# A decoder layer on one core: the mixer and the attention put into one program per engine

## What was changed

Mixer and attention no longer are two blocks. Each phase returns one function per engine, and one block calls, on every engine, the mixer's and then the attention's. The four double PSUM tiles of the mixer are used by the attention as its eight banks (PU: psX, psN; PZ: psO; PA: psS; PB: psT, psQ). The attention's tiles for the first step lie at a fixed address (`EARLY_AT`) that the mixer doesn't use; its other tiles of that kind go to the second half of `w3`'s room. Three things move:

1. Steps -2 and most of -1 of the attention (raw loads, statistics, scales, rows, gain and shift, transposes, five of eight query pieces) go into the mixer's steps 6 and 7, by the functions in `lead`. The five pieces use the two banks psS alternately; before they used psQ alone. Attention starts at step -1, unit 6 (`step(-1, 1, UNITS - 2)`).
2. What the mixer had left after `acc` of its last step goes between the units of steps -1 and 0, by the functions in `rest`: PZ, `h`, the statistics, `xcz`, `y`, PU and the rows of steps 8 and 9.
3. `weights(0)` is issued after the last raw load, `weights(1)` after the last O product, POOL's constants after unit 4 of step 0. Raw loads also wait for the rows of `xall` that they read (`x1`).

The diff, cut to its core and without the changes of indentation:

```diff
 # mixer_phase, steady
             step(MS - 1, 1, turn=False, front=False)
-            step(MS, 0, turn=False, front=False, back=False)
-            step(MS + 1, 1, turn=False, front=False, back=False, out=False)
 # sync
             sp.wait_ge(s_gain, 16 * len(loads))
+        sp.wait_ge(s_x1, MTT)
+        lead["loads"](sp)
 # tensor, step
+            if not front:
+                lead["values"](pe, s_cr, NC_ * MS)
...
+            if back and front:
+                state_rows(pe, k, front)
+            if out and front:
+                output_rows(pe, k, front)
+            if not front:
+                for i in range(lead["pieces"]):
+                    lead["query"](pe, i, s_dA, MS)
+                output_rows(pe, k)
 # scalar, step
+            if not front:
+                lead["latents"](act)
...
                 if late:
+                normal_rows(act, k)
+            if not turn:
+                lead["rows"](act, k - (MS - 2))
+            if not front:
+                for i in range(lead["pieces"]):
+                    lead["query_turned"](act, i)
 # gpsimd, step
+            if not turn:
+                lead["scales"](pl, k - (MS - 2))
                 if late:
+                row_scales(pl, k)
+            if front and not turn:
+                lead["gain"](pl, s_gain, 16 * len(loads))
 # vector, step
+            if not turn:
+                lead["stats"](dve, k - (MS - 2))
                 if late:
+                row_stats(dve, k)
                 if out:
+                gated(dve, k)
                 if late:
+                row_moments(dve, k)
+            if not front:
+                lead["latents_low"](dve)
...
+            if out and front:
+                summed(dve, k)
+            if back and front:
+                gate_rows(dve, k, par)
 # back_phase
+    def first_query(pe, i, s_dA, read):
+        if i == 0:
+            pe.wait_ge(s_ll, 1)
+            pe.wait_ge(s_dA, read)
+        at_least(pe, s_q, i - 1)
+        query(pe, psS[i % 2], 0, i)
+    def first_rows(act, q):
+        act.wait_ge(s_rs, 2 * (q + 1))
+        at_least(act, s_kvtok, q)
+        for b in range(AB):
+            normal(act, q, b, q)
 # steady
-            for k in range(-2, 2):
+        step(-1, 1, UNITS - 2)
+        for k in range(2):
 # sync
-            load(0, 0)
-            load(1, 1)
-            weights(0)
             with sp.Fori(1, AS // 2) as i:
                 for par in range(2):
                     sp.wait_ge(s_kvn, (i * 2 + (par - 1)) * (AB + 1))
+                sp.wait_ge(sems["x1"], (i * 2 + par) * 2 + 2)
...
-            sp.wait_ge(s_S, LAST)
+        sp.wait_ge(sems["op"], MS)
+        weights(0)
+        sp.wait_ge(s_O, LAST)
             weights(1)
 # tensor, step
+                if first and s == first:
+                    pe.wait_ge(s_q, lead["pieces"])
+                    pe.wait_ge(sems["dBu"], MS)
+                if isinstance(k, int) and (k, s) == (0, 0):
+                    pe.wait_ge(sems["xcz"], MS)
+                if isinstance(k, int) and (k, s) == (0, 4):
+                    pe.wait_ge(sems["h"], MS)
...
+                if isinstance(k, int) and (k, s) == (-1, 6):
+                    rest["state_rows"](pe, MS - 1)
+                if isinstance(k, int) and (k, s) == (0, 0):
+                    rest["output_rows"](pe, MS)
 # scalar, step
+                if isinstance(k, int) and (k, s) in ((-1, 7), (0, 3)):
+                    rest["normal_rows"](act, MS + k + 1)
 # gpsimd, step
+                if isinstance(k, int) and (k, s) in ((-1, 6), (0, 1)):
+                    rest["row_scales"](pl, MS + k + 1)
+                if isinstance(k, int) and (k, s) == (0, 4):
+                    constants()
 # vector, step
+                if first and s == first:
+                    dve.wait_ge(sems["acc"], MS)
...
+                if isinstance(k, int) and (k, s) in ((-1, 6), (0, 1)):
+                    rest["summed"](dve, MS + k)
+                    rest["row_stats"](dve, MS + k + 1)
+                    rest["row_moments"](dve, MS + k + 1)
+                if isinstance(k, int) and (k, s) == (-1, 6):
+                    rest["gate_rows"](dve, MS - 1, 1)
+                if isinstance(k, int) and (k, s) == (-1, 7):
+                    rest["gated"](dve, MS)
```

More of the change, by code:

```diff
@@ new lines, in output_rows @@
+    def output_rows(pe, k, front=False):
+        pe.wait_ge(s_y, k)
+        if front:
+            pe.wait_ge(s_cr, NC_ * (k + 2))
+        else:
+            pe.wait_ge(s_cr, NC_ * MS)
+            at_least(pe, s_h, k - 1)
+        for i in range(MTT):
+            for c in range(NC_):
+                last = pe.matmul(PU[:, MT + i * P:MT + i * P + P], y[:, c * MT + i * P:c * MT + i * P + P],
+                                 t["woT"][:, c, :], start=(c == 0), stop=(c == NC_ - 1))
+        last.then_inc(s_op, 1)
@@ new lines, in state_rows, with normal_rows @@
+    def state_rows(pe, k, front=False):
+        if front:
+            pe.wait_ge(s_zs, k + 2)
+        else:
+            pe.wait_ge(s_zs, MS)
+        pe.wait_ge(s_xs, k + 1)
+        for c in range(NC_):
+            for kk in range(NC_):
+                last = pe.matmul(PZ[:, c * MT:c * MT + MT], t["cW"][:, kk, c * P:c * P + P], xs[:, kk * MT:kk * MT + MT],
+                                 start=(kk == 0), stop=(kk == NC_ - 1))
+        last.then_inc(s_cp, 1)
+    def normal_rows(act, k):
+        act.wait_ge(s_rstd, 2 * (k - 1))
+        for i in range(MTT):
+            act.activation(dyn(xall, (k - 2) * MTT + i), h[:, i, :], ACT.Identity, bias=nb[:, i:i + 1], scale=rstd[:, i:i + 1]).then_inc(s_x1, 1)
@@ new lines, in step @@
+            if front:
+                lower(1)
+            if back and front:
+                gate_rows(dve, k, par)
+        steady(dve, step)
+    sems = dict(dBu=s_dBu, xcz=s_xcz, h=s_h, x1=s_x1, zr=s_zr, gain=s_gain, op=s_op, gains=16 * len(loads), y=s_y, acc=s_acc)
+    rest = dict(output_rows=output_rows, state_rows=state_rows, normal_rows=normal_rows, row_scales=row_scales, row_stats=row_stats,
+                row_moments=row_moments, gated=gated, summed=summed, gate_rows=gate_rows)
@@ L531, in weighed, with back_phase @@
     return lo * TOPK + k * n + i - lo + 1
-def back_phase(nc, t, w, ctx_in, xall, xs_rows, y_rows, out):
+def back_phase(nc, ctx, t, w, ctx_in, xall, xs_rows, y_rows, out, bank, sems, rest, base):
+    PU, PZ, PA, PB = bank
     G4 = 4
@@ new lines, in first_gain, with first_values @@
+    def first_gain(pl, s_gain, loaded):
+        pl.wait_ge(s_gain, loaded)
+        pl.wait_ge(s_kvn, AB)
+        pl.tensor_tensor(kvn[:, :, :], kvn[:, :, :], t["gain"][:, :, :], ALU.mult).then_inc(s_kvn, 1)
+        pl.wait_ge(s_kvn, AB + 1)
+        pl.tensor_tensor(kvtok[0][:, :, :], kvn[:, :, :], t["shift"][:, :, :], ALU.add).then_inc(s_kvtok, 1)
+    def first_values(pe, s_cr, read):
+        pe.wait_ge(s_kvtok, 1)
+        pe.wait_ge(s_cr, read)
+        for b in range(AB):
+            last = pe.transpose(psX[:, b * P:b * P + P], kvtok[0][:, b, :], t["ident"][:, :])
+        last.then_inc(s_kvp, 1)
@@ L1671, in decoder @@
+        norms(len(last), *last[-1])
+    return (sync, tensor, scalar, gpsimd, vector), lead
 def decoder(nc, x, ctx_in, w, out):
```

2578 lines of the change are left out of this document (1310 added, 1268 removed).

## What the kernel has to compute

```
u, z  = split(x @ W_in.T);  u = silu(conv3(u) + conv_b)
delta = softplus(u @ W_dt.T)
xs    = scan(xs * exp(delta @ A) + (delta @ B) * u);  ds = 1 + cumsum(u * xs)
x1    = layernorm(x + ((xs @ C) * z * ds) @ W_out.T)          # the mixer
kv    = concat(ln(ctx), ln(x1)) ; q = ln(x1) @ Wq              # 16 heads of 64
x2    = layernorm(x1 + softmax(q k' / 8) v @ Wout)             # the attention
x3    = layernorm(x2 + top4-of-32 experts(x2) + shared(x2))    # experts
```

## The kernel as it stood

| | us |
|---|---|
| median of 3 runs | 1059.75 |
| lowest, highest | 1058.39, 1060.04 |
| the profiled execution's own time | 1059.34 |
| its span, first to last instruction | 1057.6 |
| PE, DVE, ACT, POOL busy | 903.2, 717.3, 621.3, 487.1 |
| mean granted TensorE clock, share of full | 0.944 |

### Profiler output for the unedited kernel

The page is one execution under the profiler, slowest core; times in us unless marked ns, Lnnn a source line. Parts: engine busy times, 40 slices in busy tenths (PEclk is TensorE's granted clock), DMA queues, the critical chain, the costliest instruction groups (busy, mean ns, idle before and its releaser), DMA issues.

```text
span 1057.6 us, 19669 instructions
## 1 busy us (share of the span) xinstructions
PE 903.2 (85%) x5992; PEld 758.7 (72%) x5992; DVE 717.3 (68%) x1757; ACT 621.3 (59%) x1799; POOL 487.1 (46%) x573
## 2 busy tenths in 40 slices
PE   3739999728999999999999999999879979998970
PEld 3416666417888888887887777778659979997860
DVE  3328898723667777777678876777778645795568
ACT  3628988326777677777776676666535534553220
POOL 1000101033444344443343677776737766777772
PEclk9769999957999999999999999999999998999995
DMA  6790000041000000000000001000426757872222
GB/s 206 245 340 11 10 9 1 1 113 47 11 11 11 2 10 10 10 10 6 5 11 12 11 29 31 26 24 26 130 90 195 221 164 192 218 193 69 53 71 79
DMA packets 86918, 77.07 MB, mean 73 GB/s; under 512 B 8768, under 2 KB 76736, under 8 KB 85952
## 3 DMA queue, kind: packets, MB, share of 16 engines
q1 hardware_dynamic: 78656, 59.43, 18.7%
q0 software_dynamic: 8192, 16.79, 5.7%
HBM read 38.44 MB, written 35.65 MB: 70 GB/s over the span
## 4 chain that ended last, share of the span: by engine, by line
PE 44%; POOL 12%; DVE 10%; issue 8%; ACT 4%; DMA 1%; SPq 0%; DVEq 0%; ACTq 0%; POOLq 0%
POOL xs_rows L509 8%; PE a_Q L895 7%; PE a_O L872 7%; PE a_S L864 6%; PE a_N L843 5%; PE a_T L903 4%; PE a_T L958 2%; PE a_S L978 2%; POOL pnorm L1232 2%; PE a_O L978 2%; PE a_O L950 2%; DVE sh L1522 2%; PE a_S L950 2%; ACT probs L1078 2%; DVE nmx L1450 1%
## 5 line engine op out<-in xcount | busy, mean ns | idle before, releaser
L1078 ACT ACTIVATE probs<-a_S,nmx 128x128 f32<-128x128 f32 x512 | 181.4, 367 | 148.4 <-DVE nmx L1450 148.1
L1232 POOL TENSOR_TENSOR pnorm<-probs,rec 128x512 f32<-128x512 f32 x128 | 133.1, 1039 | 226.2 <-DVE rec L1491 226.0
L895 PE MATMUL a_Q<-lat_hi,m_parts 128*128 128x256 f32 x512 | 148.0, 351 | 9.6 <-DVE lat_lo L1440 5.8
L515 POOL DMA_INDIRECT got<-y_rows,rows x128 | 125.1, 978 | 45.4 <-issue 36.9
L509 POOL DMA_INDIRECT xs_rows<-xall,rows x128 | 126.2, 986 | 42.2 <-issue 33.8
L872 PE MATMUL a_O<-pT,kvtok 128*128 128x512 f32 x256 | 133.9, 605 | 12.4 <-DVE pT L1476 12.3
L864 PE MATMUL a_S<-kvT,qT 128*128 128x128 f32 x1024 | 135.9, 276 | 0.0
L1476 DVE COPY pT<-a_T 128x512 f32<-128x512 f32 x128 | 88.2, 689 | 61.0 <-PE a_T L903 60.1
L864 PEld LDWEIGHTS a_S<-kvT,qT 128*128 128x128 f32 x1024 | 126.4, 193 | 0.0
L1450 DVE TENSOR_REDUCE nmx<-a_S 128x4 f32<-128x512 f32 x128 | 87.6, 684 | 55.1 <-PE a_S L864 54.7
L843 PE MATMUL a_N<-oT_hi,n_parts 128*128 128x256 f32 x512 | 123.6, 305 | 1.0 <-DVE oT_lo L1456 1.0
(11 more groups left out here) (245 smaller groups left out, 2059.9 us busy)
## 6 DMA issues: line engine op xcount, KB each, us to landing
xs_rows<-zero_rows SPq DMA_DIRECT2D x24, 512.0 KB, 5.3
xj<-xs_rows SPq DMA_DIRECT2D x48, 256.0 KB
y_rows<-yj SPq DMA_DIRECT2D x48, 256.0 KB, 2.5
xin<-in_x_dram SPq DMA_DIRECT2D x8, 256.0 KB, 4.1
raw<-in_ctx_dram SPq DMA_DIRECT2D x32, 64.0 KB, 2.3
raw<-xall SPq DMA_DIRECT2D x32, 64.0 KB, 2.1
w<-in_L_ffn_gate_w_dram SPq DMA_DIRECT2D x2, 1024.0 KB, 6.5
w<-in_L_ffn_up_w_dram SPq DMA_DIRECT2D x2, 1024.0 KB, 9.6
```

Of the source, the lines that this page charges most:

```text
L515: pl.indirect_dma_start(got[:, i % GT * TOPK + k, :], None, y_rows[:, :], bass.IndirectOffsetOnAxis(ap=rows[:, k, i:i + 1], axis=0)).then_ ...
L895: last = pe.matmul(psQ[:, j * AT:j * AT + AT], l, r, start=(m == 0), stop=(m == 2))
L1078: act.activation(pr[u % 2][:, c, :], psS[u % 2][:, c * P:c * P + P], ACT.Exp, bias=nmx[u % 2][:, c:c + 1], accum_out=sm[u % 2][:, c:c + 1] ...
L1232: pl.tensor_tensor(pn[u % 2][:, :, :], pr[u % 2][:, :, :], rec[u % 2][:, :].rearrange("p (c o) -> p c o", o=1).broadcast_to([P, 4, P]), AL ...
```

## On the chip

New time over old: 0.9720, so faster.

The changed kernel took 1029.13 us (median of 4 runs, 1028.72 to 1029.72) against 1059.07 for the kernel before in the same comparison: a ratio of 0.9720, 95% interval 0.9709 to 0.9731, 29.9 us less. The forecast was 1028.7. The profiled execution took 1029.24 with a span of 1027.4 (1057.6 before). The total is close, in part because the kernel before ran at 1059.07 here and not at the 1059.75 that the forecast started from: the gain was to be 31 us and was 29.9.

The account below looks back on a forecast made before the run. A serial chain of waits bounds the seam ahead of attention, no engine. 38.4 us ahead less 2.5 (dip) and 5.8 (leftovers) is 30.1, 32.6 without dip; 31 taken, giving 1028.7 us against the 1059.75 median, range 1022 to 1037.

Parts of the forecast that it names:

- Where the gain lies: Seam between mixer and attention: gain shows as earlier first scores; everything behind moves as a block unless its waits stretch.
- Steps 6 and 7: Mixer's last steps: inserted preparation delays what follows by 2.1 us in step 6 and 0.65 in step 7; acc ends at 208.1.
- POOL beside the scans: Mixer step 6: POOL's two 1.27 us products beside VectorE's gx and acc cost 0 to 2.5 us; taken as 0.
- The dip: TensorE, after idling ahead of the third query piece: lower clock slows pieces 2 to 4 and output_rows(7); 2.5 us charged.
- half the clock until unit 4: Rival, attention's first units: clock stays at half until unit 4, costing 7 us more, time 1036; chance 0.12.
- First scores: Attention's start: first scores end at 213.7 with the dip, 211.2 without, against 249.6 before.
- The leftovers: First attention units: mixer leftovers stretch first scores to fifth O product from 18.5 to 24.3 us, giving back 5.8.
- The named carrier: First units: ScalarE's four xall rows (1.65 us) push kvT and lat_lo to 228.3, and all of VectorE behind that.
- The serial case: Rival, first units: they wait for the leftovers instead of covering them; 11 us more, time 1040; chance 0.06.
- The weights' slack: Ahead of the first expert: weights(1), issued 9.1 us later, has 10 us of slack; beyond it each us costs one.
- No dip, leftovers hidden: Rival, seam and first units: clock need not fall, VectorE's waits cover leftovers; gain 35 to 36, time 1024; chance 0.17.
- The sum with the dip: Whole change: 38.4 us ahead at first scores, less 2.5 for the dip, less 5.8 for the leftovers: 30.1 us.

Follow-up runs that it names:

- e10: On top of e5, ScalarE's first four kvn rows moved from between xall and absd in mixer step 6 to behind the delta_hi copies: 1021.81 us, ratio 0.9651.
- e2: Changed kernel with one added wait: in mixer step 7 VectorE's xs scan waits until POOL has made rstd and nb: 1026.28 us, ratio 0.9696.
- e1: Changed kernel with the second query piece's six matmuls made eight times over into the same place, filling TensorE's wait: 1026.30 us, ratio 0.9696.
- e6: Changed kernel with the mixer's leftovers between the first units left out, one-column fills standing for their counts: 1026.46 us, ratio 0.9694.
- e7: Changed kernel with ScalarE's normal_rows(8) moved behind unit 0 of step 0, behind lat_hi and kvT of the second set: 1030.39 us, ratio 0.9734.
- e3: Changed kernel with all mixer leftovers made ahead of the first unit, the attention's preparation staying in the mixer: 1039.73 us, ratio 0.9819.
- e9: Changed kernel with weights(1) issued directly ahead of the experts' first row load, 16.1 us later: 1033.25 us, ratio 0.9751.
- e5: Changed kernel with ScalarE's five query-piece copies put ahead of normal_rows(7) and first_rows(1) in the mixer's last step: 1021.96 us, ratio 0.9658.

## Afterwards

### Why the prediction came out near, and which steps missed

- **Where the gain lies: held.** Nothing changed in the attention or behind it; 29.7 of the 30.2 us by which the span fell are there at the fifth O product.
- **Steps 6 and 7: mechanism right, oversized.** `acc` was to end at 208.1 and ended at 207.2. For step 6, 2.1 us were charged: from `dBu` to `delta` it took 7.59 us before (182.62 to 190.21) and 9.39 after (182.48 to 191.87), 1.8 more, of which e10 gets back 1.5. For step 7, 0.65 was charged: from that `delta` to the next `dBu` it took 7.95 us before and 8.14 after, 0.2 more. The new work of VectorE fitted into its wait for PB nearly whole.
- **POOL beside the scans: the step that failed.** "No row shows POOL and those scans together, so 0 to 2.5 us; I take 0." I had looked at the two wide products only, and there 0 was right for the path: the first stretches one scan by 1 us, which ends at 191.01, while VectorE waits for `logd` until 191.87 in any case. The cost came from a four-column product. Before, VectorE had its moments `mv` ready 1.58 us ahead of `dBu`, and POOL's four small products for the scales were done before the `xs` scan began:

```profile
196.58 0.37 DVE L460 BATCH_NORM_AGGREGATE mv<-st 128x2 f32<-128x6 f32 x4
198.55 0.20 POOL L416 TENSOR_TENSOR nb<-mn,rstd 128x4 f32<-128x4 f32 x1
199.47 2.29 DVE L470 TENSOR_TENSOR_SCAN xs<-dA,dBu 128x1024 f32<-128x1024 f32 x1
```

After, VectorE's new statistics stand ahead of `mv`, which comes only 0.59 us ahead of `dBu`. POOL was idle and waiting for it (0.31 us ahead of `ve`), so the new `scales(1)` are not the reason. The chain from `mv` to `nb` is as long as before (1.96 and 1.97 us), and `nb` now falls just behind the start of the scan, where it took 2.22 us. So the statistics cost VectorE nearly nothing, but they used up the wait in which POOL's chain had run. ScalarE's rows and the third query piece waited for `nb`: the wait ahead of that piece was to be 3.9 us and was 5.52. By e2, taking this away is worth 2.5 us by the ratios, and 2.3 at the first `nmx`, of which 2.04 is the shorter gap (5.52 to 3.48).

- **The dip: held.** 2.5 charged, 2.2 measured by e1. It ended by T = 214, so the case of half the clock until unit 4 did not occur.
- **First scores: 1.0 late.** They were to end at 213.7 and ended at 214.68. `nb` was to be ready at 202.2 and was at 203.60: 2.0 later by the stretch, 0.6 earlier since VectorE was ahead of the forecast. Of these 1.4 us 0.4 came back on the way, in copies and a dip that were charged a little high.
- **The leftovers: mechanism right, oversized by 0.6 to 0.7.** 5.8 charged, 5.1 to 5.2 by e6. The named carrier was wrong in one part: ScalarE's four rows ahead of `kvT` cost nothing at the fifth O product (e7).
- **The rivals.** The serial case was priced at 11 us more; e3 makes it and costs 10.5, by other terms. The weights' slack of 10 us is 10.6 by e9. "No dip, leftovers hidden" failed in both halves: the dip came, and the leftovers cost 5.1. In e5, where there is no dip, they cost the same.

So the scores were put 1.0 us too early and the leftovers 0.6 too high, and within the scores 2.0 us of stretch stand against 1.0 of other terms charged too high. That these nearly cancel is luck, and so are the 0.7 us by which the kernel before ran faster in the comparison. The sum with the dip, 30.1, was nearer to the measured gain than the 31 that I took. What I missed altogether was that ScalarE's order, which I had written out instruction by instruction, was itself worth some 7 us: I took it as given, since I was asking what the change costs and not what it leaves lying.

### What to carry to other kernels

When work is woven into another stage's queues, list for each engine what stands ahead of the one instruction that another engine waits for. Here five copies of 0.6 us stood behind 3.3 us of rows which themselves waited for POOL, and moving them first was worth nearly a quarter as much as the whole change (some 7 us beside 29.9). When instructions are inserted on an engine, ask what their neighbours now lie beside, down to the smallest one, and which chain on another engine had run in the wait that they fill. And ask of a gap on TensorE what stands behind it: here the gap of 5.52 us cost another 2.2 us in slow products.

### What the runs showed of the hardware

In most of the places where both read SBUF, VectorE and POOL ran one after the other, and the shorter instruction sometimes paid the length of the longer. `nb` started 0.06 us after the `xs` scan and ended at 203.60, when the scan ended (203.61). In e10 another four-column product, `a_mn`, started at 197.02 beside VectorE's `y` (196.99, 1.23 us) and took 1.26 us in place of 0.20:

```profile
197.02 1.26 POOL L829 TENSOR_TENSOR a_mn<-a_mv,neg 128x4 f32<-128x4 f32 x1
```

The other way round it was VectorE that paid: the `acc` scan started 0.20 us behind POOL's `gain` product and took 3.25 us, 2.16 of them from the time at which that product ended (188.85), near its usual 2.29; and `kvtok`, issued at 188.93, took 3.14, about 1.1 from the scan's end (191.01). In the first units the product `pnorm`, 1.04 us elsewhere, took 1.98 beside `y`. In all of these VectorE read two tensors in SBUF. Beside `xcz`, which reads one operand from PSUM, and beside the statistics, POOL's products kept their time (1.30 and 1.29 us at T = 194.2 and 195.6 in e10).

One instruction of POOL did not fit in. `rstd`, which raises four columns to a power, takes 1.01 us, and a VectorE instruction that started behind it was not held up. In e10 the `xs` scan started 0.27 us behind it and took its usual time:

```profile
200.03 1.01 POOL L315 TENSOR_TENSOR rstd<-ve,mhalf 128x4 f32<-128x4 f32 x1
200.30 2.28 DVE L538 TENSOR_TENSOR_SCAN xs<-dA,dBu 128x1024 f32<-128x1024 f32 x1
```

In the changed kernel `y` started at 198.27, behind `a_rstd` (197.99, 1.02 us), and took 1.23. So not every overlap costs; the reason is not shown.

The Trainium skill says in "SBUF — State Buffer", section "Who interferes with whom", that a VectorE instruction with two SBUF inputs contends with a GpSimd instruction that reads SBUF, that the shared port pair is an exclusive lock, and that the order of issue decides who blocks. The traces here agree, with the numbers above, for `tensor_tensor_scan` and `scalar_tensor_tensor`; beside `rstd` they do not.
